# First key projection of the next batch moved into the last feed-forward block, with row finishing, one attention group and the batch loop rearranged

## The diff under test

1. In the last feed-forward tile of batches 0 to 2, TensorE projects key group 0 of the next batch ahead of the last two down steps; groups 1 to 3 follow after the block. They go through two other PSUM banks (`tbank`, `feat[0]`) and into other SBUF space (`qk0`, `sqL0`, `sqh0`).
2. The first key/value tile of a batch finishes two rows (0 and 1) of the last feed-forward tile, the next two tiles one row each (2 and 3, `late=True`); before, the first finished all four.
3. The batch loop is a Python loop on all engines.
4. Attention group 3 of the first query tile moves into the second query tile, as do the tails of groups 1 and 2; the second tile's first features and projection move ahead of it.

```diff
 # TensorE
             def first_q_tile(b, noff, noff2):
...
                 attend(q4 + 2, f, 2)
-                attend(q4 + 3, f, 3)
+                q_features(snap(pe, b * FU + 40), qkT, 0)
                 pe.wait_ge(a_dn, q4 + 3 + 2)
                 norms_T(4 * b + 1, b)
+                project_T(snap(pe, b * PU + PI[2]), noff2, 0, (0,))
+                pe.wait_ge(v_nt, 4 * b + 1 + 2)
+                settle(pe, pe_own)
+                minus_norms(0)
+                attend(q4 + 3, f, 3)
...
                     if not last:
                         up(g0 + NJ + i, noff, i, i)
+                    elif i == 0 and between is not None:
+                        between()
                     down_step(g0 + NJ - 2 + i, n, NJ - 2 + i, i, last=i == 1)
+            first_banks = (tbank, feat[0])
+
+            def first_group(b, n):
+                pe.wait_ge(t_ev, 4 * n + 4)
+                project_T(snap(pe, b * PU), snap(pe, (n % SLOTS) * XS), D, (0,), first_banks)
...
                 if after_ffn:
-                    project_T(u, off, D, (0,), banks=4 * n)
+                    pe.wait_ge(a_g, 16 * n + 1)
+                    project_T(u, off, D, (1,), first_banks)
                     ffn_sums(n - 1)
-                    project_T(u, off, D, (1, 2, 3), banks=4 * n)
-                    pe.wait_ge(a_yb, 4 * n + 4)
+                    project_T(u, off, D, (2, 3), first_banks)
                     pe.wait_ge(v_st, 2 * n + 1)
...
-            with pe.Fori(0, B - 1) as b:
-                row(b, False)
-            row(B - 1, True)
+            for b in range(B):
+                row(b, b == B - 1)
 # VectorE, first_q_tile
                 sums_out(8 * b + 5, tbank)
+                roots(8 * b + 5)
+                norm_rows(4 * b + 1, 8 * b + 5)
+                norms_out(4 * b + 1)
                 reciprocals(q4 + 1, 1)
                 numerators(q4 + 1, 1)
-                roots(8 * b + 5)
-                norm_rows(4 * b + 1, 8 * b + 5)
+                reciprocals(q4 + 2, 2)
+                numerators(q4 + 2, 2)
                 attention_low(q4 + 1, 0, 1)
...
 # VectorE, kv_tile
                 v_out(n, u, 0)
+                if after_ffn:
+                    y_rows(e + 1, 1, n)
+                if late:
+                    y_rows(16 * b - 3 + t, t + 1, 4 * b)
                 v_out(n, u, 1)
-                if after_ffn:
-                    dve.wait_ge(v_fr, n)
-                    y_rows(e, 0, n)
...
                     xT_out(n + 1, soff, s)
-                    if after_ffn and s < 3:
-                        silu_rows(e + s + 1, s + 1)
-                    if after_ffn and s < 2:
-                        y_rows(e + s + 2, s + 2, n)
+                    if after_ffn and s == 1:
+                        silu_rows(e + 1, 1)
+                    if late and s == SUB - 1:
+                        silu_rows(16 * b - 3 + t, t + 1)
 # ScalarE, end of the last ffn_tile: the first key group ahead of the four copies of the results
+                if between is not None:
+                    between()
                 results(n, last)
```

More of the change, by code:

```diff
@@ L153, in build_program @@
         qk0 = S[:, 2 * SUB * D:3 * SUB * D].bitcast(F16).rearrange("p (a g n) -> p a g n", a=2, g=KD)
+        sqL0 = S[:, SUB * D:SUB * D + 2 * TOK].rearrange("p (a n) -> p a n", a=2)
+        sqh0 = S[:, SUB * D + 2 * TOK:2 * SUB * D].bitcast(F16).rearrange("p (g n) -> p g n", g=KD)
         yb = xat
@@ L297, in load_x, with ffn_io @@
                 sp.dma_start(xln, x_v[ds(src, 1)].rearrange("a p s d -> p (a s) d")).then_inc(x_in, 16)
-            def ffn_io(n, load_next=None):
+            def ffn_io(n):
                 for s in range(SUB):
@@ L306, in ffn_io @@
                         "a p d -> p (a d)")).then_inc(xr_in, 16)
-                    if load_next is not None and s == SUB - 1:
-                        load_x(load_next)
                     if s:
@@ L315, in ffn_io, with row_in, row_out @@
                              yb[:, SUB - 1, :]).then_inc(o_out, 16)
+            def row_in(n, s):
+                sp.wait_ge(g_o, 4 * n + s + 1)
+                settle(sp, sp_own)
+                sp.wait_ge(xr_in, 64 * n + 16 * s + 1)
+                sp.dma_start(xres[:, s % 2, :], x_v[ds(n, 1), :, s, :].rearrange("a p d -> p (a d)")).then_inc(xr_in, 16)
+            def row_out(n, s):
+                sp.wait_ge(g_o, 4 * n + s + 1 + 2)
+                sp.dma_start(out_v[ds(n, 1), :, s, :].rearrange("a p d -> p (a d)"), yb[:, s, :]).then_inc(o_out, 16)
             def row(b, last):
@@ L320, in row @@
                 n0 = snap(sp, b * TB)
+                n3 = snap(sp, n0 + TB - 1)
                 ffn_io(n0)
@@ L325, in row @@
                     ffn_io(snap(sp, b * TB + t))
[L327 to L330, removed]
+                if last:
+                    ffn_io(n3)
+                else:
+                    row_in(n3, 0)
+                    row_in(n3, 1)
+                    row_out(n3, 0)
+                    row_in(n3, 2)
+                    load_x(snap(sp, n0 + TB + 2))
+                    row_out(n3, 1)
+                    row_in(n3, 3)
+                    load_x(snap(sp, n0 + TB + 3))
+                    row_out(n3, 2)
+                    load_x(snap(sp, n0 + TB + 4))
+                    row_out(n3, 3)
             for t in range(TB):
@@ L343, in _ @@
             sp.wait_ge(v_abc, 2)
-            with sp.Fori(0, B - 1) as b:
-                row(b, False)
-            row(B - 1, True)
+            for b in range(B):
+                row(b, b == B - 1)
             sp.wait_ge(o_out, 64 * B * TB + 1)
@@ L387, in xmov, with project_T @@
                 return xT[:, ds(off + (a * KD + k) * TOK, TOK)]
-            def project_T(u, off, first, groups=range(KD), banks=None):
+            def project_T(u, off, first, groups=range(KD), banks=proj):
                 for g in groups:
-                    if banks is not None and g < 2:
-                        pe.wait_ge(a_yb, banks + g + 1)
                     pe.wait_ge(p_free, u + g + 1)
-                    o = proj[g % 2][:, :]
+                    o = banks[g % 2][:, :]
                     for i, (wa, xa) in enumerate(((0, 0), (0, 1), (1, 0))):
@@ L411, in project_v, with square_sums @@
                 ins.then_inc(p_full, 1)
-            def square_sums(h4, r, bank=small):
+            def square_sums(h4, r, bank=small, high=sqh):
                 pe.wait_ge(v_sql, h4 + 4 + 2)
@@ L419, in square_sums, with k_features @@
                         o = bank[:, s * HEADS + g * 4:s * HEADS + g * 4 + 4]
-                        mm(o, sqh[:, g, s * P:(s + 1) * P], heads16[:, 0:4], True, False)
+                        mm(o, high[:, g, s * P:(s + 1) * P], heads16[:, 0:4], True, False)
                         ins = mm(o, sql[:, g, s * P:(s + 1) * P], heads16[:, 4:8], False, True)
                 ins.then_inc(pe_ssq, 1)
-            def k_features(f, s):
+            def k_features(f, s, src=qkT):
                 pe.wait_ge(f_free, f + 2 * s + 2)
@@ L431, in k_features @@
                             r = slice(64 * h, 64 * h + 64)
-                            ins = mm(feat[h][:, g * P:(g + 1) * P], qkT[r, xa, g, s * P:(s + 1) * P],
+                            ins = mm(feat[h][:, g * P:(g + 1) * P], src[r, xa, g, s * P:(s + 1) * P],
                                      rfb[r, wa, h * P:(h + 1) * P], k == 0, k == 2)
@@ L497, in kv_transposes, with first_q_tile @@
                 ins.then_inc(pe_kvt, 1)
-            def first_q_tile(b, noff):
+            def first_q_tile(b, noff, noff2):
                 f, q4 = snap(pe, b * FU + 32), snap(pe, 16 * b)
@@ L541, in fill @@
                         out_project(b, TB - 2, d)
[L543 to L546, removed]
+                if t > 1:
+                    q_features(f, qkT, 0)
+                    pe.wait_ge(v_nt, n + 1 + 1)
+                    settle(pe, pe_own)
+                    minus_norms(0)
                 for d in range(KD):
-                    fill(d)
+                    if d or t > 1:
+                        fill(d)
                     if d < KD - 1:
@@ L591, in ffn_sums, with ffn_tile @@
                 ins.then_inc(pe_st, 1)
-            def ffn_tile(n, off, noff, first, last, p_done=None):
+            def ffn_tile(n, off, noff, first, last, p_done=None, between=None):
                 g0 = snap(pe, 16 * n)
@@ L630, in kv_tile @@
                 for s in range(2):
+                    if after_ffn:
+                        pe.wait_ge(a_yb, 4 * n + s + 1)
                     project_v(u, off, s)
-                square_sums(32 * b + 4 * t, 8 * b + t)
+                if after_ffn:
+                    pe.wait_ge(a_yb, 4 * n + 4)
+                square_sums(32 * b + 4 * t, 8 * b + t, high=sqh0 if after_ffn else sqh)
                 project_v(u, off, 2)
                 for s in range(SUB):
-                    k_features(f, s)
+                    k_features(f, s, qk0 if after_ffn else qkT)
```

(143 more changed lines are left out.)

11 lines of the change are left out of this document (removed).

## The computation

```python
xn = layernorm(x)
q, k, v = split_heads(xn @ w_qkv.T)
phi = lambda t: exp(t @ rf.T / sqrt(64) - norm(t))
kv = einsum('bhnf,bhnd->bhfd', phi(k), v)
s = einsum('bhnf,bhfd->bhnd', phi(q), kv) / (phi(q) . phi(k).sum(n) + 1e-6)
s = s @ w_out.T + b_out
g = silu(layernorm(gelu(xn @ ternary(W_fc).T)) * ln_w + ln_b) @ ternary(W_proj).T)
out = x + s * g
```

## Baseline

| what | value |
|---|---|
| median of 3 runs | 2144.94 us (2141.38 to 2146.58) |
| profiled execution | 2140.87 us, span 2139.1 us |
| TensorE busy | 1988.4 us, 93% of the span |
| VectorE busy | 1585.6 us, 74% |
| ScalarE busy | 985.2 us, 46% |
| GpSimd busy | 443.6 us, 21% |
| granted TensorE clock | 0.974 |

### Its profile

The page is one execution under the profiler, slowest core; times in us unless marked ns, Lnnn a source line. Parts: engine busy times, 40 slices in busy tenths (PEclk is TensorE's granted clock), DMA queues, the critical chain, the costliest instruction groups (busy, mean ns, idle before and its releaser), DMA issues. The chain is left out here.

```text
span 2139.1 us, 41902 instructions
## 1 busy us (share of the span) xinstructions
PE 1988.4 (93%) x13752; PEld 933.6 (44%) x13752; DVE 1585.6 (74%) x2854; ACT 985.2 (46%) x1680; POOL 443.6 (21%) x434
## 2 busy tenths in 40 slices
PE   3888999999989999999989989999998999999995
PEld 1454344444455433444445533444445553344442
DVE  5887765688787676578877677558887777657888
ACT  3452434555534344455543344355553334345553
POOL 2432000022353200012244300002224320000223
PEclk9999999999989999999999999999998999999998
DMA  4130000011111000001101000001111000000111
GB/s 174 60 120 1 1 1 11 6 54 40 40 51 40 3 1 10 1 20 59 40 30 61 20 2 1 11 1 59 39 40 50 30 12 1 1 10 10 40 36 63
DMA packets 33423, 66.78 MB, mean 31 GB/s; under 512 B 3190, under 2 KB 3324, under 8 KB 32764
## 3 DMA queue, kind: packets, MB, share of 16 engines
q1 hardware_dynamic: 33276, 64.89, 9.1%
HBM read 48.10 MB, written 16.78 MB: 30 GB/s over the span
## 5 line engine op out<-in xcount | busy, mean ns | idle before, releaser
L353 PE MATMUL bank<-wpj,arena 128*128 (+1 forms) x2048 | 490.2, 382 | 9.4 <-DVE arena L1334 7.3
L691 ACT ACTIVATE arena<-bank 128x512 f32<-128x512 f32 (+1 forms) x560 | 321.4, 595 | 351.9 <-PE bank L353 329.7
L353 PE MATMUL bank<-xT,wfc 128*128 (+1 forms) x2048 | 481.8, 379 | 0.0
L353 PE MATMUL bank<-xT,wqkv 128*128 (+1 forms) x1536 | 362.6, 391 | 19.6 <-DVE xT L1085 6.5
L691 ACT ACTIVATE arena<-arena,wn 128x512 f16<-128x512 f32 x256 | 184.8, 722 | 288.1 <-PE bank L353 285.2
L353 PEld LDWEIGHTS bank<-wpj,arena 128*128 128x128 f16 x2048 | 197.1, 98 | 264.8 <-ACT xat L691 20.4
L1334 DVE SCALAR_TENSOR_TENSOR arena<-arena,wn 128x512 f16<-128x512 f32 x256 | 209.0, 817 | 139.6 <-ACT arena L691 133.9
L353 PEld LDWEIGHTS bank<-xT,wfc 128*128 (+1 forms) x2048 | 199.1, 98 | 241.2 <-issue 3.2
L353 PEld LDWEIGHTS bank<-xT,wqkv 128*128 128x128 f16 x1536 | 147.6, 100 | 220.3 <-issue 59.5
L1343 DVE TENSOR_TENSOR arena<-arena 128x512 f32<-128x512 f32 x240 | 212.1, 884 | 0.0
L926 POOL TENSOR_SCALAR arena<-arena 128x512 f16<-128x512 f32 x128 | 81.2, 634 | 507.4 <-ACT arena L691 479.3
(11 more groups left out here) (156 smaller groups left out, 2206.8 us busy)
## 6 DMA issues: line engine op xcount, KB each, us to landing
S<-in_L_attn_x SPq DMA_DIRECT2D x17, 1024.0 KB, 5.3
kvb<-in_L_attn_x SPq DMA_DIRECT2D x64, 256.0 KB, 2.7
out<-xat SPq DMA_DIRECT2D x64, 256.0 KB, 2.1
S<-in_L_attn_w_qkv SPq DMA_DIRECT2D x3, 1024.0 KB, 7.6
S<-in_L_ffn_W_fc SPq DMA_DIRECT2D x3, 1024.0 KB, 4.7
S<-in_L_ffn_W_proj SPq DMA_DIRECT2D x3, 1024.0 KB, 8.1
xat<-in_L_attn_w_out SPq DMA_DIRECT2D x1, 1024.0 KB, 11.9
xat<-in_L_ffn_W_fc SPq DMA_DIRECT2D x1, 1024.0 KB, 4.7
```

The costliest lines, as they stand in the source:

```text
L353: return nc.tensor.matmul(o, lhsT, rhs, start=start, stop=stop, skip_group_check=True, **kw)
L691: return nc.scalar.activation(o, i, f, **kw)
```

## Forecast, written ahead of the run

TensorE, busy 93% of the span, was taken as the bound, so time comes only from its waits. 34 - 6 + 10 + 2 = 40 us, less a few for moved waits, gave 2108 us, range 2092 to 2130.

## Measured

Faster: a run takes 3.2% less time than it did.

| what | before | after |
|---|---|---|
| median | 2144.82 us (4 runs, 2141.38 to 2146.58) | 2076.18 us (4 runs, 2075.8 to 2077.2) |
| ratio | | 0.9683, 95% interval 0.9666 to 0.9699 |
| span of the profiled execution | 2139.1 us | 2075.4 us |
| TensorE busy, 13752 matmuls in both | 1988.4 us | 1965.0 us |
| granted TensorE clock | 0.974 | 0.986 |

The kernel became 68.6 us faster; the forecast was 37 us (2108 us), and the time lies 16 us under the range. These are the line of busy times of the page after and two lines of its strip; the lone 8s of before are gone.

What follows compares the result with a forecast made beforehand.

Steps and rivals of the forecast that it cites:

- the three places that were named: Where TensorE waits: the turn to the next batch's keys, the seam of the first two query tiles, the batch loop's head.
- the turn from a batch's feed-forward block to the next batch's keys: Three times in the run, 11 us saved each time by key group 0 placed earlier and fewer late rows: 34 us.
- the seam between the first two query tiles: Four times, TensorE waits of 5.1 us in all, caused by VectorE; 2 to 3 us saved a batch: 10 us.
- the two returns of the batch loop: Head of the batch loop, a 3.6 us wait nothing releases; without the loop perhaps 2 us saved for both.
- the rows moved to later tiles: Two rows finished in later key/value tiles, about 1 us each, as VectorE has slack there: minus 6 us.
- its front: Last down steps and first key projection: key group 0 fills a 2.34 us wait and avoids a 0.99 us one, about 3.3 us.
- the first key/value tile (forecast 8): It takes 10.2 us more than the next; with two rows left, placed earlier, some 8 us should come back.
- the wait for a bank: At the turn, the first key projection waits 0.99 us for its bank; key group 0 in other banks avoids it.
- the waits that merely move: A few us taken off the 40 us sum for waits that show up elsewhere.
- The feared way to a slower kernel: Late rows and deferred attention group delay VectorE in tight tiles, gains return as waits: about 2150 us; chance of slower 0.07.

## Review

### Why the prediction was too small

The direction held, and time came back at the three places that were named. The size did not: 68.6 us came for the 37 us forecast, since one step of the reasoning failed and other terms of the sum were mis-sized. Between the two traced runs, 63.7 us apart, the turn from a batch's feed-forward block to the next batch's keys gave 37.9 us (forecast 34), the seam between the first two query tiles 19.8 (10), the two returns of the batch loop 5.5, net of a wait that they had covered (2), and the rows moved to later tiles cost 0.7 (6).

- **The main miss: the seam between the first two query tiles, forecast at 10 us in four batches.** With the old order there put back alone the kernel took 2099.8 us, 23.7 us more. The step that failed was that VectorE "does the same work afterwards, only with TensorE work put in between", so that about half of the waits would come back. VectorE was the cause and does do the same work, but its place changed. In the old order it was busy 16.00 of 23.00 us before the seam's norms and 18.89 of 25.20 us after them, so it had slack on both sides, yet for 12 us around the norms it worked without a gap. The waits, 5.1 to 5.3 us a batch (3.0 in the last), came from that order. With the norms first and one attention group later, VectorE fills the second stretch to 91% while TensorE waits 0.7 us a batch. In the last batch of the kernel before, half clock stood in place of the third wait: 12 matmuls behind the second took 5.30 us for 2.76 us.
- **The batch loop, forecast at 2 us for two returns.** With the hardware loop back on all engines the kernel took 2087.7 us, 11.5 us more, of which its trace shows about 6 us at the two returns. The forecast read a wait of 3.6 us at one return and counted 2 us for both, without a reason, and no other engine's return was in it. TensorE's loop alone cost 7.5 us (a wait of 4.26 us at each of the two returns, with slower matmuls behind it), the other engines' loops alone 9.1 us (norms 1.2 us later, and slower matmuls behind that wait).
- **The late rows, forecast to cost 6 us.** They cost 0.7 us by the two traces, and 1.5 us by the run with all rows back in the first key/value tile: the later tiles, in which VectorE was busy 23.28 of 32.40 us before, took the rows in.
- **The turn, forecast at 34 us, was nearly right:** 37.9 us by the traces, three times 5.2 to 5.3 us at its front, the last down steps and the first key projections (forecast 3.3), and 7.0 to 8.0 us in the first key/value tile (forecast 8). With all four rows back in that tile the kernel took 2094.1 us, 17.9 us more, and VectorE was busy 20.55 of 21.00 us in the stretch: it sets that tile, as forecast. With the first key group back behind the block it took 2084.6 us, 8.5 us more, where the forecast for the front makes 9.9; the wait for a bank, a part of that forecast, went with the new banks and not with the order.
- **The clock was in no term.** The forecast let time come only "from the few places where it waits". TensorE was busy 23.4 us less for the same 13752 matmuls. In the last down steps of a turn that is time on the path, 1.7 us a turn. How much of the rest is on the path was not separated: with four rows VectorE sets the first key/value tile, but that tile with two rows took 2.0 us longer in one batch when the matmuls behind its first wait ran at half clock.

Of the waits that merely move, for which 3 us were taken off, one showed: 2.3 us for the norms of a batch's first query tile, where the loop's wait had covered it, in batches 1 and 2. The feared way to a slower kernel, late rows that hold VectorE up in tight tiles, did not show (0.7 us).

Together, the main cause of the 68.6 us is work of VectorE moved off the few stretches in which TensorE waited for it: the seam (23.7 us) and the rows of the turn (17.9 us), with the loop (11.5 us) and the first key group (8.5 us) behind them. What stays open is where 7.0 us went, not much more than such a sum of four can be trusted to, how the seam's gain divides among the three moves in it, and how much of the loop's wait on TensorE is the fetch of instructions.

### What to carry to other kernels

Before halving a wait "because the other engine does the same work", look at its busy time in the stretches on both sides: with slack next door (here it was 70 and 75% busy) a reordering can remove nearly all of it, and with none (in the first key/value tile, 98%) work has to leave the stretch. Price a wait of TensorE with the half clock that may follow, and a loop's way back on every engine, since a wait that is removed can show one that it covered. When one change has several parts, putting each back alone shows what each is worth in the finished kernel.

### What the runs showed of the hardware

- The way back of a long loop (a whole batch) cost TensorE 3.0 to 4.5 us with nothing that releases it: 3.58 and 3.02 us in the kernel before, 4.26 us twice with the loop on TensorE alone, 4.48 and 4.43 us with it on all engines. The short loop over two key/value tiles shows no such wait at its return (0.72 us at 631.15 in the changed kernel, ended by VectorE). The Trainium skill, Runtime: NRT & Kernel Launch, section "Instruction fetch mechanics", says that a taken branch to instructions outside the small window held for the engine stalls until they are fetched. The traces agree with it: the wait is at the far return alone, and with the loop on TensorE alone two transfers of instructions, 16 KB each, run in each wait of 4.26 us, where the changed kernel has one at that place and no wait. The second of them ends 1.8 us before TensorE goes on, so they do not account for the whole wait.
- The clock has two levels in these rows, 2.4 and 1.2 GHz: 12 matmuls of 512 columns take 2.75 us at a granted clock of 1.00 or, behind a wait, up to 5.30 us (granted clock 0.50 from 1789.1 to 1794.3 us in the kernel before). The same wait does not always bring it: behind 2.25 us of idle time 16 matmuls took 3.77 us, behind 2.36 us in another batch of the same run 5.26 us. So a single trace gives the cost of a wait only to within that.
